# Thirteen split groups a phase in place of twelve, and a new order of their work, in a recommender tower

**Profiler page.** The page is one execution under the profiler, slowest core; times in us unless marked ns, Lnnn a source line. Parts: engine busy times, 40 slices in busy tenths (PEclk is TensorE's granted clock), DMA queues, the critical chain, the costliest instruction groups (busy, mean ns, idle before and its releaser), DMA issues.

```text
span 647.7 us, 6378 instructions
## 1 busy us (share of the span) xinstructions
PE 609.7 (94%) x2006; PEld 372.0 (57%) x2006; DVE 568.3 (88%) x534; ACT 310.6 (48%) x395; POOL 444.4 (69%) x408
## 2 busy tenths in 40 slices
PE   0498899999999999999999999999999999999898
PEld 0145455565756666565757566665656565666563
DVE  0258879999999999999999999999999999989850
ACT  0334534563645554564636465544646364635422
POOL 6766558878786868777787868687777545555640
PEclk9999899999999999999999999999999999999999
DMA  9699859594857759393858577493939485350200
GB/s 194 144 332 300 260 154 347 138 356 117 291 176 222 261 147 336 67 382 62 322 149 284 184 217 267 131 352 67 381 63 340 127 276 190 127 198 1 71 1 0
DMA packets 125985, 130.13 MB, mean 201 GB/s; under 512 B 60735, under 2 KB 67663, under 8 KB 125952
## 3 DMA queue, kind: packets, MB, share of 16 engines
q1 hardware_dynamic: 116975, 128.23, 60.8%
q0 software_dynamic: 5120, 1.32, 1.7%
q10 hardware_dynamic: 3856, 0.18, 0.5%
HBM read 123.31 MB, written 6.39 MB: 200 GB/s over the span
## 4 chain that ended last, share of the span: by engine, by line
PE 76%; DVE 8%; SPq 5%; issue 3%; DMA 3%; POOL 2%; ACT 2%; ACTq 0%; DVEq 0%; POOLq 0%
PE z L734 36%; PE z L724 11%; PE z L726 11%; PE z L725 11%; SPq L252 2%; DVE raw_bank L639 2%; DVE low_v L620 2%; PE z L747 2%; DMA logits<-in_dense_ctx 2%; DVE whole L652 2%; SPq L301 2%; DVE raw L645 2%; POOL low_g L362 1%; DMA rot<-fields 1%; PE z L811 1%
## 5 line engine op out<-in xcount | busy, mean ns | idle before, releaser
L734 PE MATMUL z<-whole,w 128*128 128x512 f32 (+2 forms) x672 | 313.3, 595 | 3.3 <-DVE whole L652 2.5
L362 POOL TENSOR_TENSOR low_g<-raw,high_g 128x1024 fp32r<-128x1024 f32 x80 | 190.6, 2383 | 96.0 <-ACT high_g L474 95.8
L474 ACT ACTIVATE high_v<-raw_bank 128x1024 fp32r<-128x1024 f32 (+1 forms) x112 | 114.6, 1023 | 174.8 <-DVE raw_bank L639 170.8
L734 PEld LDWEIGHTS z<-whole,w 128*128 128x128 f32 (+2 forms) x672 | 126.2, 190 | 110.4 <-issue 93.8
L351 POOL DMA_INDIRECT emb<-in_tables,ids_all x160 | 156.0, 975 | 39.1 <-issue 35.0
L652 DVE TENSOR_TENSOR whole<-bc,xk 128x1024 f32<-128x1024 f32 (+1 forms) x144 | 157.6, 1095 | 11.6 <-PE z L734 6.1
L620 DVE TENSOR_TENSOR low_v<-raw_bank,high_v 128x1024 fp32r<-128x1024 f32 (+1 forms) x112 | 136.2, 1216 | 10.2 <-ACT high_v L474 7.0
L724 PE MATMUL z<-high_v,w_high 128*128 128x512 f32 (+1 forms) x224 | 113.8, 508 | 6.5 <-DVE low_v L620 6.5
L639 DVE TENSOR_TENSOR raw_bank<-bc,xk 128x1024 f32<-128x1024 f32 x96 | 117.6, 1225 | 1.6
L474 ACT ACTIVATE high_g<-raw 128x1024 fp32r<-128x1024 f32 x80 | 84.3, 1054 | 35.6 <-PE z L726 28.0
L645 DVE TENSOR_TENSOR raw<-bc,xk 128x1024 f32<-128x1024 f32 x80 | 97.0, 1213 | 1.5 <-ACT xk L485 1.4
(11 more groups left out here) (70 smaller groups left out, 386.2 us busy)
## 6 DMA issues: line engine op xcount, KB each, us to landing
bc<-fields SPq DMA_DIRECT2D x64, 1024.0 KB, 8.9
rot<-fields SPq DMA_DIRECT2D x16, 1280.0 KB, 7.1
bc<-fields SPq DMA_DIRECT2D x16, 768.0 KB, 6.5
rot<-fields SPq DMA_DIRECT2D x16, 512.0 KB, 3.9
fields<-xt SPq DMA_DIRECT2D x64, 80.0 KB
bc<-fields SPq DMA_DIRECT2D x32, 128.0 KB, 6.7
rep<-fields SPq DMA_DIRECT2D x48, 80.0 KB
emb<-in_tables,ids_all POOLq DMA_INDIRECT x160, 4.7
```

The lines of the kernel that those rows point to most:

```text
L362: pool.tensor_tensor(low["g"][0:m, k % PART_SLOTS["g"]], raw[0:m, k % RAW_SLOTS], high["g"][0:m, k % PART_SLOTS["g"]], ALU.subtract).then_ ...
L474: act.activation(high[kind][0:m, k % slots], src, ACT.Copy).then_inc(high_ready[kind], 1)
L734: ins = nc.tensor.matmul(z[layer][:, :], w[layer][0:m, WHOLE_AT[layer, t], :], whole[0:m, k % WHOLE_SLOTS, u], start=(t == GT * TAKEN[laye ...
```

**Timings so far.**

- median of 3 runs: 653.04 us (652.18 to 653.15)
- the profiled execution: its own time, its span: 649.55 us, 647.7 us
- TensorE, VectorE, ScalarE, GpSimd busy: 94%, 88%, 48%, 69% of the span
- mean granted clock of TensorE: 0.997 of full speed
- instructions: 6378

**Task.**

```python
for idx, (W, b) in enumerate(params):           # W0: 39x39x128, W1, W2: 39x64x128
    z = relu(jnp.einsum('bhd,bkd,hks->bsd', x0, xk, W) + b[None, :, None])
    if idx != 2:
        xk = z[:, :64, :]; direct.append(z[:, 64:, :])
    else:
        direct.append(z)
logit = jnp.sum(jnp.concatenate(direct, axis=1), axis=-1)
h = relu(concat([logit, dense_ctx]) @ W_top1 + b_top1)
y = relu(h @ W_top2 + b_top2) @ W_top3
```

**Patch.**

`KIND` is changed in layers 1 and 2. In layer 1 one whole group becomes a g group, so that it has three v (1, 4, 7), three g (3, 6, 8) and four w (0, 2, 5, 9). Layer 2 keeps its numbers of each kind (v 0, 3, 7; g 2, 5, 6; w 1, 4, 8, 9) at other places. Layer 0 is as before. In all, a phase has 13 split groups in place of 12, six of them with the low part on GpSimd in place of five. `TAKEN` is written anew: layer 0 begins with its whole group 1 from chunk 1 on, and layer 1 takes two whole groups first. GpSimd's list has the third low part of layer 1, and gathers, folds and half tiles are put at other places. ScalarE's list is cut at other places to follow.

```diff
-KIND = {0: "vwww", 1: "wvgwwvgwvw", 2: "gvwgvgwvww"}
-TAKEN = {0: (0, 1, 2, 3), 1: (0, 3, 1, 4, 2, 7, 5, 9, 6, 8), 2: (2, 1, 0, 3, 4, 6, 5, 8, 7, 9)}
+KIND = {0: "vwww", 1: "wvwgvwgvgw", 2: "vwgvwggvww"}
+TAKEN = {0: (1, 0, 2, 3), 1: (0, 2, 1, 3, 4, 5, 6, 9, 7, 8), 2: (1, 0, 2, 4, 3, 5, 8, 9, 7, 6)}
+TAKEN_FIRST = (0, 1, 2, 3)
+def taken(layer, c):
+    return TAKEN[layer] if layer or c else TAKEN_FIRST
```

GpSimd's list before the regular phases:

```diff
             for c in range(3):
                 gather(c)
+            gather(3, range(0, 4))
             low_part(1, 0, 0)
-            gather(3, range(0, 2))
+            gather(3, range(4, 6))
             low_part(1, 0, 1)
             stack_part(1, 0)
-            gather(3, range(2, 6))
+            low_part(1, 0, 2)
+            gather(3, range(6, 8))
             low_part(2, 0, 0)
-            gather(3, range(6, 8))
+            gather(3, range(8, GATHERS))
             low_part(2, 0, 1)
-            gather(3, range(8, GATHERS))
             low_part(2, 0, 2)
...
             low_part(1, 1, 1)
             gather(4, range(6, 8))
+            low_part(1, 1, 2)
             stack_part(1, 1)
             gather(4, range(8, GATHERS))
             fold2(0)
```

GpSimd's list in a regular phase (`more`, `third` and `second` say that the chunk exists):

```diff
             for p in range(1, CHUNKS + 1):
                 if more:
-                    gather(p + 4, range(0, 3))
+                    gather(p + 4, range(0, 1))
...
                 if third:
                     low_part(1, p + 1, 0)
                 if more:
-                    gather(p + 4, range(3, 5))
+                    gather(p + 4, range(1, 3))
                 if third:
                     low_part(1, p + 1, 1)
                 if more:
-                    gather(p + 4, range(5, 6))
+                    gather(p + 4, range(3, 4))
+                if third:
+                    low_part(1, p + 1, 2)
+                if more:
+                    gather(p + 4, range(4, 5))
                 if third:
                     stack_part(1, p + 1)
                 if second:
                     low_part(2, p, 0)
+                if more:
+                    gather(p + 4, range(5, 6))
+                if second:
                     low_part(2, p, 1)
                 if more:
-                    gather(p + 4, range(6, 9))
+                    gather(p + 4, range(6, 8))
                 if second:
                     low_part(2, p, 2)
+                    stack_part(2, p)
+                if more:
+                    gather(p + 4, range(8, 9))
+                if third:
+                    fold01(p + 1)
                 if more:
                     gather(p + 4, range(9, GATHERS))
-                if third:
-                    fold01(p + 1)
-                if second:
-                    stack_part(2, p)
```

ScalarE's list before the regular phases (the same for chunk 1) and in one:

```diff
-            high_parts(1, 0)
+            high_parts(1, 0, 0, 5)
             stack_part(1, 0)
+            high_parts(1, 0, 5)
...
-                    high_parts(1, p + 1, 0, 3)
+                    high_parts(1, p + 1, 0, 2)
                     turned(p + 3)
-                    high_parts(1, p + 1, 3)
+                    high_parts(1, p + 1, 2, 5)
                     stack_part(1, p + 1)
+                    high_parts(1, p + 1, 5)
-                    high_parts(2, p, 0, 2)
+                    high_parts(2, p, 0, 1)
                     layer0_out(p + 2)
-                    high_parts(2, p, 2, 4)
+                    high_parts(2, p, 1, 3)
                     layer1_direct(p + 1)
-                    high_parts(2, p, 4)
+                    high_parts(2, p, 3)
```

TensorE, in `split_group` and likewise in `whole_group`, which matmul clears the bank:

```diff
-                    first = t == GT * TAKEN[layer][0]
+                    first = t == GT * taken(layer, c)[0]
```

More of the change, by code:

```diff
@@ L546, in _ @@
             layer2_out(0)
-            high_parts(1, 1)
+            high_parts(1, 1, 0, 5)
             stack_part(1, 1)
+            high_parts(1, 1, 5)
             left_factor(3)
@@ L734, in whole_group @@
                     ins = nc.tensor.matmul(z[layer][:, :], w[layer][0:m, WHOLE_AT[layer, t], :], whole[0:m, k % WHOLE_SLOTS, u],
-                                           start=(t == GT * TAKEN[layer][0]), stop=(layer == 0 and t == T0 - 1))
+                                           start=(t == GT * taken(layer, c)[0]), stop=(layer == 0 and t == T0 - 1))
                 ins.then_inc(whole_free, 1)
@@ L757, in one_layer @@
                     pe.wait_ge(xt_ready, 2 * min(CHUNKS, c + 4) if c else 6)
-                for g in TAKEN[layer]:
+                for g in taken(layer, c):
                     if KIND[layer][g] == "w":
```

**Estimate beforehand.** The prediction took TensorE's own work as the bound, with VectorE close behind. Gains of 0.3 at start and phase 1, 4.6 over twelve periods and 0.5 in the tail made 5.4: 653.04 to 647.6 us, range 644.8 to 651.5.

**After the run.** Change in run time: -1.1%.

The changed kernel takes 645.13 us (median of 4 executions, 644.98 to 645.60), the kernel before, now with 4 executions, 653.1 (652.18 to 653.69). The ratio is 0.9889, with a 95% interval from 0.9867 to 0.9910. The forecast was 647.6 with a range from 644.8 to 651.5. Between the medians the change is worth 8.0 us, between the two profiled executions 4.6 (644.98 against 649.55), where the sum said 5.4. So there are two things to explain: whether the 4.6 came the way it was argued, and where the other 3.4 are.

The account below looks back on a forecast made before the run.

Parts of the forecast that it names:

- the sum: Whole kernel: gains of 0.3 at start and phase 1, 4.6 in phases 2 to 13, 0.5 in the tail; 5.4 us.
- What bounds the kernel: Regular periods: TensorE's own work is the bound, with VectorE nearly full behind it; period 35.70 us before.
- TensorE's sum: TensorE's work in a regular phase, added up from its records: 35.65 us before, 35.31 after the change.
- VectorE's floor: Shortest regular period VectorE's work allows, its period less its waits: about 35.2 us.
- The rule of the Trainium skill: Optimize the highest-occupancy engine first; judge TensorE by FLOPs and weight loads. It makes VectorE the bound, giving 653.0 us.
- Least and greatest lag: From VectorE's first layer 0 product to TensorE's first layer 0 matmul: between 4.35 and 5.4, 1.0 us of room.
- Twelve periods, 4.6: Phases 2 to 13: each gains 0.34 + 0.04 = 0.38 us, twelve times, 4.6 us.
- the 0.05 that was lost before: Regular period before: 35.70 us against TensorE's work of 35.65, with both engines waiting a little.
- Tail, 0.5: Layer 2 of chunk 15: TensorE ends 20.4 after VectorE's start in place of 21.0; 0.5 us with rounding.
- Start and phase 1, 0.3: Before phase 2: more weight splitting costs 0.5, GpSimd holds phase 1's entry to about 113.8; together a 0.3 us gain.
- I take the same difference off: The old kernel's median lies 3.5 above its profiled execution; carried over to the new kernel, 653.04 - 5.4 = 647.6 us.
- the case More: Start: GpSimd catches up before phase 1, up to 2.6 us more gain, 645.0 us; chance 0.12.

Follow-up runs that it names:

- the 653.75 one: The kernel before, unchanged, profiled once more in an execution at a mean granted clock of 0.995; 653.75 us.
- the filler: The kernel before with 6 and 4 matmul records on unused data ahead of layer 0 of chunks 1 and 2; 650.70 us, ratio 0.9969.
- the first trace: The originally profiled execution of the kernel before, unchanged, at a mean granted clock of 0.997; 649.55 us.
- fourteen groups: The changed kernel with layer 2's group 4 also made g, with a fourth low part on GpSimd; 676.31 us in one execution.

**Why the prediction was right, and where it was not.**

- **What bounds the kernel.** Right. The period followed TensorE's sum (35.32 by the forecast, 35.34 measured), and VectorE's floor of 35.2 was 35.11. The rule of the Trainium skill (Perfetto Trace Analysis, Identifying the Most-Contended Engine), by which the prediction had VectorE as the bound and the time at 653.0, did not hold here: VectorE was 98% busy, its instructions stayed as they were, and the time fell to 645.13. Of the rule's two measures of TensorE only the weight loads were worked out, not the FLOPs.
- **Least and greatest lag.** Right, and the runs show it from four sides: the half tile 2.5 late lengthens the period by 1.7, a whole group more for the same buffers closes the room, a fifth buffer opens it, and the measured lag is 5.60 (5.4). What I had not seen is how much of the change hangs on it. I costed the thirteenth group as 0.34 of TensorE's work and the order as its cover; either alone, in the places that I gave it, is 6 us slower than before. The g group also takes a whole product out of the ring of buffers, and without that the order doesn't fit.
- **Twelve periods, 4.6.** From the end of phase 1, at 149.5 and 149.4, to the end of layer 2 of chunk 13 (its last matmul starts at 577.5, just ahead of the first of the earlier trace rows, and at 573.2) the trace has 428.0 and 423.8: 4.2. A period gave 0.35, not 0.38: of the 0.05 that was lost before, 0.02 to 0.03 remains, and the last of the twelve gave 0.3 (35.43 to 35.12).
- **Tail, 0.5.** From there to the half tile of chunk 15 it was 49.75 and is 49.27. Of the 0.5, 0.4 lie in layer 2 of chunk 15 (18.08 to 17.66), as forecast.
- **Start and phase 1, 0.3.** Mis-sized. Against the profiled execution it came out at 0.1 (149.4 against 149.5). Against a usual execution, the 653.75 one, the changed kernel is 117.78 - 114.28 = 3.5 ahead at the entry to phase 1 and 4.3 ahead at 149.4 (153.7 there). Its parts up to the entry: it starts layer 0 of chunk 2 at 90.70 in place of 93.80, 0.8 of that because the reload of `rot` came earlier, which differs between executions, and 2.3 because of the opening. VectorE starts on the whole groups at 89.34, and TensorE can take the first 1.36 later; in the kernel before they start at 90.17, and TensorE must wait for the low part of the v group, which stands behind them in VectorE's order, 3.6 later. The last 0.4 lie behind that start. I had seen this opening and given it nothing, since GpSimd would hold the entry at 113.8. GpSimd does hold it, to 114.28. But the 113.52 of before that I set beside it was that of a rare execution.
- **"I take the same difference off."** This is the step that failed. The 3.5 between the profiled execution and the median were not an addition to any kernel's time. They were mostly the fall of the clock in chunk 2, ahead of phase 1 (2.4 of the 4.3 between two traces, 2.5 by the filler), on the path of the kernel before and hidden by GpSimd's list in the changed one. Summed against the 652.0 span of the usual execution, the account closes: 4.3 up to 149.4, 4.2 in the periods, 0.5 in the tail are 9.0, and the span is 643.0.
- **The rivals.** The time lies on that of the case More (645.0), but not for its reason: GpSimd did not catch up before phase 1, and TensorE waited for it at 112.34. That is luck: 645.13 lies below the forecast's own range of 645.3 to 649.5, and is inside the whole range only because that was drawn to take in this case.
- **Left open.** The gain of 2.3 from opening with a whole group was read by comparison of two traces; no run undid the opening alone. Also open is why the clock falls ahead of layer 0 of chunk 2 in one execution of the kernel before and ahead of that of chunk 1 in another. The idle time ahead of chunk 2 depends on when the transfer of `rot` lands (VectorE's first product of it starts at 84.76 in the first trace and at 86.89 in the 653.75 one) and on how early TensorE has finished, and that is as far as the traces go.

**What to carry to other kernels.**

Where two engines are both nearly full, a cheaper instruction mix helps only if the loop between them has room: work out from the buffers and from the slowest side engine how far one may be ahead (the least and the greatest lag), and change order, buffers and kinds of work together. Before a difference between a profiled execution and the median is carried over, compare profiles of two executions and find the stretch in which they differ; it may be one that the change covers. An order that starts with the work that is ready first can gain right behind an idle time; here the comparison of two traces gives it 2.3 us.

**What the runs showed of the hardware.**

TensorE's granted clock fell to half at an idle time: it was 0.50 from 90 to 95 in the changed kernel, around the start behind 4.86 us idle, and 0.55 from 95 to 100 in the kernel before (653.75), behind 4.26. The work took 2.4 and 2.7 us longer. Of the shorter idle times the length alone does not tell: 2.50 (kernel before, 649.55), 2.82 (kernel before with the filler, 651.77) and 2.08 (fourteen groups) had a fall behind them, with 0.88 from 66 to 80, 0.75 from 95 to 100 and 0.82 from 95 to 100; 1.55 (kernel before, 649.55), 2.42 (653.75) and 2.45 (650.54) had none. Matmuls on unused data in the gap kept the mean at 1.00 in all eight executions of the changed kernel that had them and in seven of ten of the kernel before. What a fall costs depends on what stands behind it: about 2.5 us in the kernel before, none that can be measured in the changed one.
